# State updates of a first Mamba layer as matmuls into PSUM, and q/k spilled by block, in an eight-core hybrid kernel

**Profile.** One profiled execution on the slowest core, in us unless ns is written; L12 is line 12 of the kernel. 1 busy time (PEld: TensorE's weight loads), 2 busy tenths in 40 slices (PEclk: granted clock), 3 DMA queues, 4 the chain that ended last, 5 costly groups with the idle time before them and its releaser, 6 DMA issues.

```text
span 1019.7 us, 6145 instructions; the slowest of 8 cores (1007.1 to 1019.7 us)
## 1 busy us (share of the span) xinstructions
PE 628.9 (62%) x2072; PEld 345.5 (34%) x2072; DVE 734.3 (72%) x834; ACT 589.7 (58%) x436; POOL 236.0 (23%) x96
## 2 busy tenths in 40 slices
PE   3711111259999979533799998975245164624877
PEld 1200000244566655322456665542013011101535
DVE  4799999868999998972564674878775756545632
ACT  1742233026855425000479989679999998999101
POOL 0244455202244433310110110212111303030000
PEclk9855555578999979767599999996556567756879
DMA  8000000020122100009222245000900800000000
GB/s 270 5 0 0 0 0 0 1 83 1 62 82 64 41 1 1 0 23 121 83 62 62 84 71 54 0 1 0 144 1 0 83 1 0 0 0 1 21 0 21
DMA packets 18286, 36.75 MB, mean 36 GB/s; under 512 B 2104, under 2 KB 12864, under 8 KB 17872
## 3 DMA queue, kind: packets, MB, share of 16 engines
q1 hardware_dynamic: 18256, 36.38, 16.7%
HBM read 32.17 MB, written 4.19 MB: 36 GB/s over the span
## 4 chain that ended last, share of the span: by engine, by line
PE 26%; ACT 11%; DVE 8%; issue 4%; DMA 2%; POOL 1%; SPq 1%; DVEq 0%; ACTq 0%
PE pb L1192 5%; PE pb L1204 4%; PE pb L1220 4%; PE pb L1237 3%; PE pb L1230 3%; PE pb L1289 2%; ACT score L1029 2%; ACT score L1024 2%; ACT log_m L1008 2%; ACT score L1019 2%; DMA k_stack<-qk_parts 2%; POOL score L1074 1%; PE pa L1278 1%; DVE score L791 1%; DVE n_c L805 1%
## 5 line engine op out<-in xcount | busy, mean ns | idle before, releaser
L1074 POOL TENSOR_TENSOR score<-score,log_m 128x2048 f32<-128x2048 f32 x16 | 73.1, 4570 | 366.8 <-ACT score L1010 366.8
L942 ACT ACTIVATE decay<-delta_dx,neg_a 128x511 f32<-128x511 f32 x128 | 81.6, 709 | 110.9 <-DVE state L594 110.7
L594 DVE TENSOR_TENSOR_SCAN state<-decay,state 128x2048 f32<-128x2048 f32 x32 | 142.1, 4440 | 0.9
L1192 PE MATMUL pb<-mt,w 128*128 128x512 f32 x256 | 119.8, 610 | 0.0
L98 ACT ACT_TABLE_LOAD x57 | 73.1, 1283 | 75.6 <-PEq L402 73.9
L791 DVE TENSOR_SCALAR score<-pa 128x512 f32<-128x512 f32 x128 | 83.7, 683 | 46.0 <-PE pa L1278 34.7
L1204 PE MATMUL pb<-w,h 128*128 128x256 f32 x512 | 114.8, 379 | 0.0
L1061 POOL TENSOR_TENSOR y<-y,state 128x1024 f32<-128x1024 f32 x30 | 70.9, 2365 | 152.9 <-DVE state L594 152.9
L1204 PEld LDWEIGHTS pb<-w,h 128*128 128x128 f32 x512 | 97.3, 190 | 20.1 <-issue 6.4
L1278 PE MATMUL pa<-q_stack,k_stack 128*128 128x512 bf16 x128 | 56.4, 474 | 72.2 <-DVE score L791 29.8
L1289 PE MATMUL pb<-score,v_n 128*32 128x512 f32 x256 | 43.0, 833 | 79.2 <-DVE v_n L818 79.2
(11 more groups left out here) (164 smaller groups left out, 985.8 us busy)
## 6 DMA issues: line engine op xcount, KB each, us to landing
w<-in_w SPq DMA_DIRECT2D x32, 512.0 KB, 3.6
q_stack<-qk_parts SPq DMA_DIRECT2D x32, 128.0 KB, 8.9
k_stack<-qk_parts SPq DMA_DIRECT2D x32, 128.0 KB, 9.7
qk_parts<-w_in_xa SPq DMA_DIRECT2D x1, 1536.0 KB, 5.1
qk_parts<-qk_part SPq DMA_DIRECT2D x1, 1536.0 KB, 5.0
w_in_xa<-in_x SPq DMA_DIRECT2D x2, 512.0 KB, 4.1
w_in_xa<-in_w_in SPq DMA_DIRECT2D x1, 1024.0 KB, 7.7
out<-x_res SPq DMA_DIRECT2D x2, 512.0 KB, 2.9
```

The lines of the kernel that those rows point to most:

```text
L594: dve.tensor_tensor_scan(out=flat, data0=decay[:, n % 2].rearrange("p c t -> p (c t)"), data1=flat, initial=0.0, op0=ALU.mult, op1=ALU.add ...
L942: last = act.activation(decay[:, n % 2, c, 1:], delta[:, c, 1:], ACT.Exp, scale=neg_a[:, c, n:n + 1])
L1074: pool.tensor_tensor(s, s, att["log_m"][:, h % 2], ALU.subtract).then_inc(diff_pool, 1)
L1192: last = pe.matmul(bank, w_1[:, e % 2, k, f * P:(f + 1) * P], mt[:, k], start=k == 0, stop=k == KD - 1)
```

**Starting point.**

| stretch of the span, us | PE busy | DVE busy | ACT busy | POOL busy | granted clock |
|---|---|---|---|---|---|
| 100 to 150 (first block) | 6.70 | 48.29 | 15.01 | 27.06 | 0.50 |
| 150 to 200 (first block) | 7.14 | 48.46 | 7.67 | 22.21 | 0.50 |
| 300 to 350 (second block) | 50.00 | 49.09 | 25.57 | 23.69 | 1.00 |
| 550 to 600 (third block) | 50.00 | 34.68 | 45.27 | 9.10 | 1.00 |
| 600 to 650 (third block) | 46.83 | 29.20 | 42.56 | 4.54 | 0.97 |
| 650 to 700 (third block) | 40.63 | 38.61 | 38.84 | 8.73 | 0.95 |
| 750 to 800 (third block) | 23.06 | 36.21 | 48.87 | 9.04 | 0.64 |
| 850 to 900 (third block) | 26.46 | 31.90 | 46.75 | 9.70 | 0.70 |

**Computes.**

```python
# Mamba, D = 256, DI = 512, NS = 16, T = 512
dt = softplus(dt_r @ dt_proj_w.T + dt_proj_b)
dA = exp(dt[:, :, None] * A)
h = dA * h + (dt * xt)[:, :, None] * Bt[:, None, :]     # over time
y = einsum('bdn,bn->bd', h, Ct)                          # then + xc * D_skip, * silu(z), @ out_proj_w.T
...
# attention, 16 heads of 16; q and k are normalised
cos = einsum('bhsd,bhtd->bhst', q, k)
attn_score = (1.0 + arccos(clip(cos, -1 + EPS, 1 - EPS))) ** (-3.2)
n_r, n_c = attn_score.sum(-1), attn_score.sum(-2)
k_tilde = n_r[..., :, None] ** -1 * attn_score * n_c[..., None, :] ** -1
out = einsum('bhst,bhtd->bhsd', k_tilde / max(k_tilde.sum(-1), 1e-12), v) @ w_out.T + b_out
```

**Patch.** In the first block alone, the multiplication by B leaves VectorE. TensorE transposes dx and B; ScalarE scales the identity by a column of B into a diagonal matrix, and matmuls of dx by two such diagonals leave dx times B for two values of n in PSUM. VectorE scans one channel block at a time from there, in pieces of 256 elements, two values of n and two halves of the time, 128 scans in place of 16. For channel blocks 0 and 1 VectorE multiplies by C and GpSimd adds into y; for blocks 2 and 3 GpSimd multiplies and TensorE sums, by matmuls with the identity. The second block keeps the old scheme. In both layers the two layer norms that follow each other are worked out from one set of statistics.

The q/k parts are written to DRAM in two blocks by twelve transfers, in the order of the stacks; a stack holds four heads, there are two stacks that take turns, and each is loaded by six transfers in place of sixteen. In the attention, Exp writes its sums itself, in 16 activations of 512 elements for each group of four heads in place of two of 4096, and VectorE's sums are gone. The fixed orders of the second and third blocks are changed as well (not shown).

```diff
-PAIRS = ((0, 0), (0, 1), (1, 0), (0, 2), (1, 1), (2, 0), (1, 2), (2, 1))
+PAIRS = ((0, 3), (1, 3), (2, 2))
...
+def mamba_pair_steps():
+    s = mamba_front() + [("b_turn",), ("dx_c", 0), ("dx_c", 1), ("diag", 0), ("p_decay", 0), ("dx_turn", 0), ("dx_c", 2), ("dx_c", 3),
+                         ("u_mm", 0), ("dx_turn", 1), ("u_mm", 1), ("p_decay", 1), ("bc_parts",), ("dx_turn", 2), ("dx_turn", 3),
+                         ("p_decay", 2), ("c_rows", 0)]
+    for i in range(C * NS // 2):
+        m, c = divmod(i, C)
+        s += [("p_scan", i)]
+        s += [("u_mm", i + 1)] if 1 <= i < C * NS // 2 - 1 else []
+        s += [("p_decay", i + 3)] if i + 3 < C * NS // 2 else []
+        s += [("p_weigh", i)]
+        s += [("y_sum", i - 1)] if i % C in (0, 3) and i else []
+        if m + 1 < NS // 2:
+            s += [("diag", m + 1)] if c == 0 else []
+            s += [("c_rows", m + 1)] if c == 2 else []
+    return s + [("y_sum", C * NS // 2 - 1), ("p_gate",), ("out",), ("hand", 0), ("hand", 1)]
...
-    return s + [("t_squares", J - 1), ("t_sizes",), ("t_norm",), ("t_turn", 0), ("t_turn", 1), ("spill",)]
+    s += [("t_squares", J - 1), ("t_sizes",), ("t_norm",)]
+    return s + [("t_turn", 0), ("spill", 0)] + stacks[0:1] + [("t_turn", 1), ("spill", 1)] + stacks[1:]
...
-    parts_dram = nc.dram_tensor("qk_parts", (NB, P, PARTS, 2 * KD, T), BF16, kind="Internal").ap()
+    parts_dram = nc.dram_tensor("qk_parts", (NB, KD, 2, PARTS, DH, HC, T), BF16, kind="Internal").ap()
...
+        p_state = state[:].rearrange("p a (b n) t -> p (a b) n t", n=2)
+        p_decay = decay[:].rearrange("p a (b n) t -> p (a b) n t", n=2)
+        dx_t = h1[:, 0].rearrange("p f t -> p (f t)").rearrange("p (j c) -> p j c", j=J)
+        diag = h1[:, 1].rearrange("p f t -> p (f t)").rearrange("p (m j n t) -> p m j n t", m=2, j=J, n=2)
+        c_sb = w_1[:].rearrange("p a k f -> p (a k f)").rearrange("p (m n t) -> p m n t", m=2, n=2)
+        b_t = w_2[:].rearrange("p a f d -> p (a f d)")[:, 0:J * NS].rearrange("p (j n) -> p j n", n=NS)
+        def u_bank(i):
+            return pb[:, 2 * (i % 2):2 * (i % 2) + 2]
...
-                    def spill():
-                        sp.wait_ge(parts_ready, 2)
-                        sp.dma_start(parts_dram[qkv.seq], qkv.parts).then_inc(spilled, 16)
-                        sp.wait_ge(spilled, 16)
-                    def stack(i):
-                        if i:
-                            sp.wait_ge(s_mm, i * HC * J)
-                        src = parts_dram[i // 2].rearrange("(h d) a c t -> a c d h t", d=DH)
-                        for n, (a, b) in enumerate(PAIRS):
-                            rows = slice(n * DH, (n + 1) * DH)
-                            sp.dma_start(q_stack[rows], src[a, i % 2]).then_inc(stack_loaded, 16)
-                            sp.dma_start(k_stack[rows], src[b, KD + i % 2]).then_inc(stack_loaded, 16)
+                    def spill(k):
+                        sp.wait_ge(parts_ready, k + 1)
+                        for side in range(2):
+                            for n in range(PARTS):
+                                dst = parts_dram[qkv.seq, k, side, n].rearrange("d h t -> h d t")
+                                sp.dma_start(dst, qkv.parts[:, n, KD * side + k]).then_inc(spilled[k], 16)
+                    def stack(g):
+                        if g >= 2:
+                            sp.wait_ge(s_mm, (g - 1) * HG * J)
+                        if g % NG == 0 or g == NG + 2:
+                            sp.wait_ge(spilled[g % NG // 2], 2 * PARTS * 16)
+                        q, k = (parts_dram[g // NG, g % NG // 2, side, :, :, g % 2 * HG:(g % 2 + 1) * HG] for side in range(2))
+                        at = 0
+                        for a, count in PAIRS:
+                            rows = slice(at, at + count * DH)
+                            at += count * DH
+                            sp.dma_start(q_stack[rows, g % 2], q[a:a + 1].to_broadcast([count, DH, HG, T])).then_inc(stack_loaded[g % 2], 16)
+                            sp.dma_start(k_stack[rows, g % 2], k[0:count].rearrange("b d h t -> (b d) h t")).then_inc(stack_loaded[g % 2], 16)
...
-                    def u_stats():
+                    def u_norm():
                         dve.wait_ge(a_rs, 1)
-                        cha.step(layer_apply(dve, ua, xa[:, mamba], a_mv, a_rstd))
-                        layer_stats(cha, dve, ua, a_stats, a_mv, a_var)
-                    def u_norm():
+                        layer_apply(dve, va, xa[:, mamba], a_mv, a_both).then_inc(va_ready, 1)
+                    def u_keep():
                         dve.wait_ge(a_rs, 2)
-                        layer_apply(dve, va, ua, a_mv, a_rstd).then_inc(va_ready, 1)
+                        layer_apply(dve, ua, xa[:, mamba], a_mv, a_rstd).then_inc(u_kept, 1)
...
+                    def dx_c(c):
+                        if c == 0:
+                            dve.memset(y[:, C:], 0.0).then_inc(odd_zero, 1)
+                        dve.wait_ge(delta_ready, c + 1)
+                        dve.tensor_tensor(dx[:, c], delta[:, c], xc[:, c], ALU.mult).then_inc(dx_ready, 1)
+                    def p_scan(i):
+                        m, c = divmod(i, C)
+                        if i == 2:
+                            dve.wait_ge(skip_ready, 1)
+                        if m:
+                            dve.wait_ge(y_added if c < 2 else y_summed, 2 * (m - 1) + c % 2 + 1)
+                        dve.wait_ge(u_ready, i + 1)
+                        dve.wait_ge(decay_ready, i + 1)
+                        for hf in range(2):
+                            for n in range(2):
+                                a = slice(hf * T // 2, (hf + 1) * T // 2)
+                                before = p_state[:, c, n, T // 2 - 1:T // 2] if hf else 0.0
+                                if hf:
+                                    dve.wait_ge(half_scanned, 2 * i + n + 1)
+                                dve.tensor_tensor_scan(out=p_state[:, c, n, a], data0=p_decay[:, c, n, a],
+                                                       data1=u_bank(i)[:, hf, n * T // 2:(n + 1) * T // 2], initial=before,
+                                                       op0=ALU.mult, op1=ALU.add).then_inc(scan_done if hf else half_scanned, 1)
+                    def p_weigh(i):
+                        m, c = divmod(i, C)
+                        if c < 2:
+                            dve.wait_ge(scan_done, 2 * i + 2)
+                            dve.wait_ge(c_copied, m + 1)
+                            dve.tensor_tensor(p_state[:, c], p_state[:, c], pa[:], ALU.mult).then_inc(weighed, 1)
+                    def p_gate():
+                        dve.wait_ge(y_added, NS)
+                        dve.wait_ge(y_summed, NS)
+                        for hf in range(2):
+                            a = slice(hf * T // 2, (hf + 1) * T // 2)
+                            cha.inc(dve.tensor_tensor(y[:, 0:2, a], y[:, 0:2, a], y[:, C:, a], ALU.add))
+                            cha.step(dve.tensor_tensor(y[:, 2:C, a], y[:, 2:C, a], pb[:, 4:6, a], ALU.add))
+                            dve.tensor_tensor(y[:, 0:C, a], y[:, 0:C, a], gate[:, :, a], ALU.mult).then_inc(y_gated, 1)
...
-                    def t_sum(g, hh):
-                        if g >= 1:
-                            dve.wait_ge(v_ready, 2 * g)
-                        dve.wait_ge(s_ready, 2 * g + hh // 2 + 1)
-                        cht.inc(dve.tensor_reduce(att["n_c"][:, hh], att["score"][:, g % 2, hh], AX.X, ALU.add))
                     def t_keys(g, hf):
                         h = (g % NG) * HG + 2 * hf
-                        n_c, v_n = att["n_c"][:, 2 * hf:2 * hf + 2], att["v_n"]
-                        cht.sync()
+                        n_c, v_n = att["n_c"][:, g % 2, 2 * hf:2 * hf + 2], att["v_n"]
+                        dve.wait_ge(s_ready, 2 * g + hf + 1)
...
+                        cha.inc(act.activation(a_both[:], a_mv[:, :, 1], ACT.Ln, scale=1.0 + LN_EPS, bias=eps_2[:, 0:1]))
+                        cha.step(act.activation(a_rstd[:], a_mv[:, :, 1], ACT.Ln, bias=eps[:, 0:1]))
+                        act.activation(a_both[:], a_both[:], ACT.Exp, scale=-0.5).then_inc(a_rs, 1)
+                        act.activation(a_rstd[:], a_rstd[:], ACT.Exp, scale=-0.5).then_inc(a_rs, 1)
...
+                    def dx_turn(c):
+                        act.wait_ge(dx_turned, c + 1)
+                        act.activation(dx_t[:, :, c * P:(c + 1) * P], pb[:, 4 + c % 2].rearrange("p (j d) -> p j d", j=J),
+                                       ACT.Identity).then_inc(dx_t_ready, 1)
+                    def diag_(m):
+                        if m == 0:
+                            act.wait_ge(bt_ready, 1)
+                        if m >= 2:
+                            act.wait_ge(u_ready, C * (m - 1))
+                        for j in range(J):
+                            for n in range(2):
```

(145 more changed lines are left out.)

58 lines of the change are left out of this document (33 added, 25 removed), and 46 rows, old and new, of the table WEAVE.

**Effect.** New time over old: 0.9664, so faster.

The changed kernel takes 988.47 us (median of 4 runs) against 1022.08 us of the kernel before beside it, a ratio of 0.9664 with a 95% interval of 0.9639 to 0.969: faster by 3.4%. The prediction was 992 us, between 966 and 1022. In the profile the slowest core's span went from 1019.7 to 988.0 us.

What follows compares the result with a forecast made beforehand. VectorE was taken to set the first block's pace; in the third, TensorE's chain before 718 us, then a nearly full ScalarE. Sum: 40 + 3 + 5 + 7 less 26, 29 us off, 992 us, between 966 and 1022.

Steps and rivals of the forecast that it cites:

- main step: First block: the multiplication by B and half of that by C leave VectorE, which sets the pace; minus 40 us.
- the handover: Opening of the third block: spilling q/k by block saves 5 us of the 15.4 us that all engines wait.
- the third block: ScalarE pays about 26 us for Exp in small pieces; VectorE's absent sums give back about 7 us.
- turning dx and building the diagonals: First block, ahead of the scans: turning dx and building the first diagonals adds some 6 us.
- the layer norm: The shorter layer norm gives 3 us.
- VectorE's work: First block: of 144.1 us, 36.6 and 18.3 us go, some 7 us for cuts come; about 98 us left.
- The price of a cut: First block: cutting each scan into eight costs about 0.06 us a piece, some 7 us over 128.
- VectorE's idle time: First block: VectorE's 144.1 us before run almost without idle time; no term for added idle time.
- The strongest way to end slower: First block: TensorE stays at the low clock, some 49 us longer, about 1,081 us; chance of slower overall 0.14.
- The margin: First block: per pair of n, TensorE's products take 7.1 us and sums 3.6 us, against VectorE's 12.3 us.
- Exp: Third block: 56.9 us become 90.8 us in 128 pieces of 709 ns, plus perhaps 8 us reading out sums.
- the first groups of Exp: Third block: before 718 us TensorE's chain sets the pace and hides part; behind it ScalarE pays about 26 us.

**Why the prediction was right, and where its steps were off.**

The prediction was 992 us, 29 us less than before, and the time is 988.47 us. Its main step carries the result. The sizes of several others were off: the first block gave 9 us less than predicted and the handover 5 us less, and the third block cost 15 us less. That these misses nearly cancelled is luck.

**The main cause.** The first block became 34.0 us shorter in the slowest core (210.2 to 176.3 us; over all eight cores 209.8 to 174.2 us); the whole span of the slowest core lost 31.7 us. With the old form of the state updates put back in that block alone, everything else changed, the four shortest of the eight cores took 1014.8 us on average, against 980.4 us with the change and 1014.5 us before it. The mechanism is the one predicted: VectorE set the pace with three passes over all states, and the multiplication by B (36.6 us) and half of that by C left it for TensorE, ScalarE and GpSimd. VectorE still sets the pace of the scans: it is busy 24.5 of 25 us. When the sums into y were taken off TensorE, and its other matmuls ran slower at a granted clock of 0.81 in place of 1.00, the scan phase took 109.3 in place of 111.0 us with the same 24.5 us.

**Its size.** Predicted for the first block were 40 us from the state updates, with 6 us for turning dx and building the diagonals already taken off, and 3 us from the layer norm; measured are 34.0 us for all of it. VectorE's work was foreseen almost exactly: about 98 us were to be left of 144.1 us (the terms themselves add up to 97), and in the scan phase it fell from 144.0 to 98.5 us. The price of a cut was right as well, 0.06 us against some 0.05 us: two scans of 256 elements start 0.60 us apart, where the long scans took 70.9 / 128 = 0.554 us for as many elements, although a single piece shows as 0.666 us, or 0.721 us where its start value comes from the state. The term that was missing is VectorE's idle time. The prediction had it unchanged, almost nothing; it grew from 4.5 to 12.2 us in that phase, with 5.6 us of waiting for TensorE's last sum at the end and 4.6 us for the copied C rows. Ahead of the scans 8.2 us were spent and not 6; the layer norm gave 2.8 us, and what follows the scans became 1.5 us shorter.

**TensorE kept up.** The strongest way to end slower was that TensorE stays at its low clock of 1.2 GHz, for 1,081 us. Before the change it stood there for the whole scan phase, granted clock 0.50, with 6.7 us of work in 50; after it, with 41.9 and then 44.7 us of work in 50, the granted clock was 0.94 and 1.00, the level of 2.4 GHz. The Trainium skill says in "TensorE: Matmul & The Clock Gate", section "What's actually happening": "the default state is throttled, and activity releases the throttle". The trace agrees. The margin was smaller than predicted: TensorE worked 93.5 / 8 = 11.7 us for each pair of state indices, not 7.1 + 3.6 = 10.7 us, against VectorE's 12.3 us. A record of the products took 63.4 / 256 = 0.25 us and not 0.22 us, and the matmuls that spread the C rows were not in the sum.

**The handover.** Every engine waits 15.4 us ahead of the third block, and 5 us of that were to go, as q and k are written to DRAM in halves. Measured: 15.3 us, nothing. The step failed because it looked at the size of what is left to write and not at the queue. SyncE issues the second half's six transfers only behind the first stack's six loads, at 424.7 us, 4.1 us after the data was ready; issuing them takes 6.8 us, where the one large transfer of before was issued in 0.3 us. The second stack's loads read the first half only, but stand behind these transfers in the queue; the last one is issued at 435.2 us, and the block opens 12.7 us later. From the last part to the third block it was 26.7 us before and is 27.3 us. Loading both stacks' first half ahead of the second half's transfers was not tried.

**Exp.** Predicted were 42 us more on ScalarE and a price of 26 us in time; both sizes were off. The pieces take 0.614 us and not 0.709 us: the decays, whose row served as a measure, read their scale from a tile, where Exp has a constant. And a read of the sum, 187 ns long, lies for the most part inside its neighbours: two activations start 0.61 us apart. So ScalarE got 21.5 us more. The Trainium skill states in "ScalarE: Activation LUTs", section "What ACT_TABLE_LOAD costs", 186 ns plus 0.833 ns an element for an activation with constants, about 93 ns more for an operand from a tile, and an overlap of about 93 ns between neighbours. For 512 elements that makes an estimate of 613 and 706 ns; the trace agrees, with 614 and 714 ns. In time the 21.5 us cost 6.8 us: with Exp in large pieces again, and no sums anywhere, the third block took 529.4 us over the eight cores against 536.2 us (and the four shortest cores of the kernel 975.0 against 980.4 us). That the first groups of Exp are hidden and the later ones paid for was right: up to the fourth of eight groups the two kernels are level, and from there to the last Exp the small pieces cost 10 us, 3.5 us of which what follows gives back.

**The third block as a whole.** Predicted were 26 us more and 7 us less, 19 us net; it is 4.1 us longer in the slowest core and 3.2 us over all eight. ScalarE's stretch, from the block's start to the end of the last Exp, grew from 464.1 to 472.4 us, and what follows it shrank from 71.9 to 67.8 us. So the term that was mis-sized is what ScalarE pays: its stretch grew by 8 us and not by 26. That the missing sums pay for part of it holds only together with the new order: put back right ahead of their use, the sums cost 45.8 us (58.1 us with large Exp pieces), but in the order of before, the summing Exp without VectorE's sums made the kernel some 10 us slower. If the 21.5 us of ScalarE cost no more than themselves, VectorE's sums were worth at most 21.5 - 10 = 11 us or so there. So the new order, the two stacks or both give something back; they were not taken apart. The stacks did not end TensorE's waits for the load of k: 26.9 us in three waits before, and after (the waits of the third block)

```profile
PE pa L1481 <- DMA k_stack<-qk_parts: 21.5, 1, 21.5
```

in a single one, at the first stack of the second sequence, which cannot be loaded ahead of its spill.

**What to carry to other kernels.**

Where one engine makes several passes over the same data and is full, moving a pass to an idle engine is worth that pass's rows, less a fixed price for each cut that the new layout needs and less the idle time of a pipeline that now spans four engines, at its start and at its end. Take the price of a cut from how far apart two starts lie, on a row with the same operands (constant or tile): here single scans show as 0.67 and 0.72 us, but they advanced 0.60 us each. A busy time is not a price in time: here 21.5 us on ScalarE were worth 6.8 us, and 71.5 us on VectorE between 46 and 58 us in one fixed order and at most some 11 us in another. Where engines take several streams in a fixed order, undo one part inside the new order as well as alone in the old one before saying what it is worth.

**What the runs showed of the hardware.**

A scan of 256 elements shows as 0.666 us with a constant start value and as 0.721 us with one read from a tile, against 4.433 us for 2048, which gives about 2.1 ns for an element and 0.13 us for an instruction ((4.433 - 0.666) / 1792). But scans in a row overlapped and advanced 0.60 us each, so that a cut cost only some 0.05 us. Reading out an activation's sum shows as an instruction of its own of 187 ns, but 16 pairs in a row advanced 0.61 us each, the time of the activation alone. TensorE's granted clock was 1.00 on all eight cores from 75 to 125 us of the changed kernel, each with 44.7 to 44.9 us of matmuls in 50; in the run of a kernel that differs only in later matmuls it was 0.81 to 0.82 on all eight from 25 to 35 us, where the changed kernel had 1.00 with the same matmuls.
